# Fusing the last attention batch's finish with the first pair's FFN, and splitting the stack transfers, in a token-embedding, attention and expert-FFN kernel

**Profiler page.** The page is one execution under the profiler, slowest core; times in us unless marked ns, Lnnn a source line. Parts: engine busy times, 40 slices in busy tenths (PEclk is TensorE's granted clock), DMA queues, the critical chain, the costliest instruction groups (busy, mean ns, idle before and its releaser), DMA issues. The chain is left out here.

```text
span 948.9 us, 15011 instructions
## 1 busy us (share of the span) xinstructions
PE 827.7 (87%) x5664; PEld 328.0 (35%) x5664; DVE 552.6 (58%) x1193; ACT 462.9 (49%) x1061; POOL 131.8 (14%) x148
## 2 busy tenths in 40 slices
PE   5674899987997998799799879979998679999995
PEld 5240232342342234234223423423334134445442
DVE  5033754576876457687645767767783227565642
ACT  0010254554664455466445556646665335565653
POOL 0010100011101001110100111010010025454564
PEclk9975579998998999899999999999999579999998
DMA  8409470109436100843610060061000072918280
GB/s 149 69 34 150 86 82 1 35 3 129 88 57 83 45 1 3 120 87 67 82 47 1 2 82 1 3 82 47 3 13 2 16 166 44 183 43 168 66 167 24
DMA packets 62049, 60.03 MB, mean 63 GB/s; under 512 B 23953, under 2 KB 54297, under 8 KB 61977
## 3 DMA queue, kind: packets, MB, share of 16 engines
q1 hardware_dynamic: 61977, 59.07, 35.4%
HBM read 38.83 MB, written 2.57 MB: 44 GB/s over the span
## 5 line engine op out<-in xcount | busy, mean ns | idle before, releaser
L903 DVE TENSOR_REDUCE max_parts<-bank 128x1 f32<-128x512 f32 x512 | 331.6, 684 | 177.2 <-PE bank L1070 175.1
L825 ACT ACTIVATE probs<-bank 128x384 f32<-128x384 f32 (+1 forms) x768 | 312.4, 465 | 196.0 <-PE bank L1033 194.9
L1033 PE MATMUL bank<-q_stack,k_stack 99*128 99x384 bf16 (+1 forms) x768 | 230.6, 329 | 4.2 <-ACT probs L825 3.8
L1070 PE MATMUL bank<-k_stack,q_stack 96*128 96x512 bf16 x512 | 207.4, 408 | 15.9 <-DMA k_stack<-part 13.1
L1011 PE MATMUL bank<-probs,v_tiles 128*32 128x384 f32 (+1 forms) x1536 | 159.7, 489 | 1.7 <-ACT heads_out L810 1.6
L1033 PEld LDWEIGHTS bank<-q_stack,k_stack 99*128 99x128 bf16 x768 | 72.9, 100 | 205.6 <-ACT probs L825 154.2
L1244 ACT ACTIVATE hid<-bank,biases 128x704 f32<-128x704 f32 x96 | 77.6, 844 | 56.0 <-PE bank L1304 55.8
L1273 DVE SCALAR_TENSOR_TENSOR prod<-bank,biases,cwb 128x352 f32<-128x352 f32 x96 | 55.4, 580 | 60.6 <-PE bank L1289 56.0
L1231 POOL TENSOR_TENSOR acc<-acc,prod 128x352 f32<-128x352 f32 x84 | 78.2, 932 | 59.7 <-DVE prod L1273 55.7
L784 POOL TENSOR_TENSOR part<-qk_rest,part 128x352 bf16<-128x352 f32 x24 | 20.4, 852 | 422.0 <-DVE part L951 422.0
L1047 PE MATMUL bank<-x,tok_m 128*64 128x512 f32 x256 | 69.0, 637 | 8.0 <-DMA text_in<-in_txt 8.0
(11 more groups left out here) (146 smaller groups left out, 612.7 us busy)
## 6 DMA issues: line engine op xcount, KB each, us to landing
cwb<-gates_by_expert SPq DMA_DIRECT2D x24, 704.0 KB, 12.7
x<-in_x SPq DMA_DIRECT2D x64, 256.0 KB, 9.1
q_stack<-part SPq DMA_DIRECT2D x48, 132.0 KB, 5.9
k_stack<-part SPq DMA_DIRECT2D x48, 132.0 KB, 6.4
h_res<-h_new SPq DMA_DIRECT2D x4, 528.0 KB, 3.0
recip<-recip_rows SPq DMA_DIRECT2D x32, 66.0 KB, 2.5
h_all<-h_res SPq DMA_DIRECT2D x4, 528.0 KB, 3.0
out<-outs SPq DMA_DIRECT2D x16, 128.0 KB, 2.4
```

Source lines behind the costliest of these rows:

```text
L825: nc.scalar.activation(probs[:, group % 3, h, 0:n], src, ACT.Exp, scale=SCALE).then_inc(exp_done, 1)
L903: nc.vector.tensor_reduce(max_parts[:, c, H * j + h, i % 2:i % 2 + 1], src[:, :], AX.X, ALU.max)\
L1033: last = nc.tensor.matmul(bank[:, 0:n], ks[par][0:ROWS + 3, h, P * kt:P * kt + P], qs[par][0:ROWS + 3, h, QC[qc]], start=True, stop=True)
L1070: last = nc.tensor.matmul(bank[:, :], queries(h, j), ks[par][0:ROWS, h, HALF * (i % 2):HALF * (i % 2) + HALF], start=True, stop=True)
```

**Timings so far.**

| what | value |
|---|---|
| median of 3 runs (lowest, highest) | 956.65 us (951.9, 962.88) |
| profiled execution: time, span | 950.68 us, 948.9 us |
| PE / DVE / ACT / POOL busy | 87% / 58% / 49% / 14% |
| spans of slots 1 to 7 | 71.4, 95.9, 71.4, 95.9, 71.0, 69.1, 70.8 us |
| PE's waits for the shift DMA, slots 1 to 7 | 5.4, 4.2, 5.5, 4.9, 4.2, 4.9, 0 us |
| granted clock, 556-564, 564-570, 570-590, 590-611.5 us | 1.00, 0.65, 0.94, 1.00 |
| granted clock, 740-750, 751.4-760.7, 766.2-778, 778-785 us | 0.50, 0.61, 0.71, 1.00 |
| DMA moved in 766.2-778 us | 238 GB/s |

**Computes.**

```python
h = tokenise(x, W)                      # patches of 16, rfft, weights: 64 x 16 = 1024 tokens
h = concatenate([h, txt], axis=1)       # and 32 tokens of text: L = 1056
h = h + attention(layernorm(h))         # 4 heads of 16, softmax over all tokens, projection and bias
h = h + ffn(layernorm(h))
def ffn(x):                             # 8 experts, all computed, two of them gated in per token
    cw = top-2 of softmax(x @ gate_w + gate_b), zero elsewhere
    return sum over e of cw[:, e] * (gelu(x @ w1[e] + b1[e]) @ w2[e] + b2[e])
```

**Change tried.** The two blocks become one. The first pair's gates (`cwb`) lie in memory whose earlier tiles are dead during slot 7, and their six loads are issued as soon as that pair's gates are stored, ahead of the last batch's denominators. The last batch's reciprocal, normalise and finish steps run among products 0 to 14 of the first pair. The norm steps of the first pair in slot 7 come two to seven units earlier. In every slot the first six stack DMAs are placed at unit 1, between the denominators' first move (unit 0) and the two later ones (now unit 2), and the other six at unit 3.

```diff
-AT_STACK = [3, 12]
+AT_SPREAD = [0, 2, 2]
+AT_STACK = [1, 3]
...
-            if u == 0 and "finish" in stages:
-                for i in range(3):
+            for i in range(3):
+                if "finish" in stages and u == AT_SPREAD[i]:
                     order.append(("spread", i, b - 1, 1 - par, q, g))
...
-        FIRST_NORM = dict(zip([52, 54, 56, 59, 60, 61, 62, 63, 66, 68, 70, 73, 75, 77, 79, 81, 83, 85, 88],
+        FIRST_NORM = dict(zip([50, 51, 52, 54, 55, 56, 57, 58, 60, 62, 64, 66, 68, 70, 72, 74, 76, 78, 81],
...
-            for stage, i in (("spread", 0), ("recip", 0), ("spread", 1), ("spread", 2)):
-                side(stage, i, 7, 1, 3, g7)
-            for i in range(USES["finish"]):
-                side("normalise", i, 7, 1, 3, g_epilogue)
-                side("finish", i, 7, 1, 3, g_epilogue)
...
+        AT_CLOSE = {0: ("recip", 0), 2: ("normalise", 0), 3: ("normalise", 1), 4: ("normalise", 2),
+                    10: ("finish", 0), 12: ("finish", 1), 14: ("finish", 2)}
+        def run_phase2(eng, product, norm_step, fold_step, close_step=None, norm_first=False):
+            for p in range(PAIRS):
+                for m in range(PER_PAIR):
+                    c, e = divmod(m, E)
+                    if not norm_first:
+                        product(p, c, e)
+                    if p + 1 < PAIRS:
+                        for name, i in AT_NORM.get(m, []):
+                            norm_step(eng, name, i, p + 1)
+                    if p == 0 and m in AT_CLOSE and close_step:
+                        close_step(*AT_CLOSE[m], B - 1, 1, PAIRS - 1, g_epilogue)
+                    if norm_first:
+                        product(p, c, e)
+                    if p > 0 and m in AT_FOLD:
+                        fold_step(p - 1, AT_FOLD.index(m))
...
+                load_gates(0)
+                for i in range(3):
+                    side("spread", i, B - 1, 1, PAIRS - 1, g_epilogue)
+                for p in range(PAIRS):
+                    if p == 0:
+                        side("finish", USES["finish"] - 1, B - 1, 1, PAIRS - 1, g_epilogue)
+                    else:
+                        store(p - 1)
+                    if p + 1 < PAIRS:
+                        store_gates(sp, p + 1)
+                        load_gates(p + 1)
```

More of the change, by code:

```diff
@@ L235, in build, with sbe @@
         zeroed = sem("zeroed")
-        phase1 = ExitStack()
+        ot = [sb(f"heads_out{i}", [P, L]) for i in range(2)]
+        den = sb("den", [P, H * L // P])
+        recip = sb("recip", [P, L])
+        on = sb("on", [P, L])
+        phase1, early = ExitStack(), ExitStack()
         def sb1(name, shape, dt=F32):
             return phase1.enter_context(nc.sbuf_tensor(name, shape, dt))
[L242 to L248, removed]
+        def sbe(name, shape, dt=F32):
+            return early.enter_context(nc.sbuf_tensor(name, shape, dt, side="right"))
+        qk_part = [sbe(f"part{i}", [P, L], BF16) for i in range(3)]
+        xt = [sbe(f"x{i}", [P, NPATCH + 1, 4, V]) for i in range(2)]
+        text_in = sbe("text_in", [TXT, 2, D])
+        h_new = sbe("h_new", [P, L])
+        qk_rest = sbe("qk_rest", [P, L])
+        qs = [sb_(f"q_stack{i}", [P, H, LP], BF16) for i, sb_ in enumerate((sbe, sb1))]
+        ks = [sb_(f"k_stack{i}", [P, H, LP], BF16) for i, sb_ in enumerate((sbe, sb1))]
         v_tiles = [sb1(f"v_tiles{i}", [P, KT, H, 32]) for i in range(2)]
@@ L262, in build @@
         probs_tail = [sb1(f"probs_tail{i}", [P, WQ]) for i in range(NCH)]
[L263 to L266, removed]
+        phase1.close()
+        early.close()
+        N_HID, N_PROD, FOLDS, STORES, LAG = 4, 2, 3, 5, 2
+        cwb = [ctx.enter_context(nc.sbuf_tensor(f"cwb{i}", [P, E, L], F32, side="right")) for i in range(2)]
+        hid = sb("hid", [P, N_HID, 2, CH])
+        prod = sb("prod", [P, N_PROD, CH])
+        acc = [sb(f"acc{i}", [P, L]) for i in range(2)]
+        outs = [sb(f"outs{i}", [P, KT, 2, D]) for i in range(2)]
+        out_tail = [sb(f"out_tail{i}", [TXT, 2, D]) for i in range(2)]
         g_values0 = USES["tokenise"] + USES["project"]
@@ L406, in step_bank @@
         def step_bank(i, g):
-            return banks[(g + i) % 8] if in_prologue(g) else banks[i] if in_epilogue(g) else side_bank
+            return banks[(g + i) % 8] if in_prologue(g) else banks[6] if in_epilogue(g) else side_bank
         def all_free(i, g):
-            return in_prologue(g) and g + i in (1, 2, 4, 5, 8, 9, 11, 12) or in_epilogue(g) and i in (1, 2)
+            return in_prologue(g) and g + i in (1, 2, 4, 5, 8, 9, 11, 12)
         def full(eng, i, g):
@@ L616, in norm_tensor @@
                 if i == 0:
-                    if isinstance(p, int) and p == 0:
+                    if p == 0:
                         pe.wait_ge(max_done, MAXU * B)
+                    elif p == 1:
+                        pe.wait_ge(side_free, g_epilogue)
                     pe.wait_ge(h_stored, 16 * (p + 1))
@@ L682, in load_ffn @@
             eng.dma_start(w2_sb[:, :, :], w2.rearrange("e n c -> n e c")).then_inc(ffn_loaded, 16)
+        AT_NORM = {}
+        for m, step in zip([0, 1, 2, 3, 4, 4, 5, 5, 6, 7, 8, 9, 10, 11, 12, 13, 14, 15, 16], NORM):
+            AT_NORM.setdefault(m, []).append(step)
+        AT_FOLD = [4, 9, 12]
+        AT_CLOSE = {0: ("recip", 0), 2: ("normalise", 0), 3: ("normalise", 1), 4: ("normalise", 2),
[15 more added lines that the diff above has]
+                        fold_step(p - 1, AT_FOLD.index(m))
         with nc.Block() as block:
@@ L773, in _, with load_gates, store @@
                            lambda eng, name, i, p: store_gates(sp, p) if name == "turn" else None)
-                sp.wait_ge(ffn_loaded, 16 * N_FFN)
+                def load_gates(p):
+                    at_least(sp, y_read, PER_PAIR * (p - 1))
+                    for c in range(NCH):
+                        for bp in range(2):
+                            src = cw_dram.rearrange("e (b l) -> b e l", b=B)[2 * p + bp, :, chunk[c]]
+                            sp.dma_start(cwb[p % 2][D * bp:D * bp + D, :, chunk[c]],
+                                         src.unsqueeze(0).broadcast_to([D, E, CH])).then_inc(cw_loaded[p % 2][c], 16)
+                def store(p):
+                    sp.wait_ge(out_read, FOLDS * (p + 1))
+                    for bp in range(2):
+                        rows = out[2 * p + bp, 0:IMG, :].rearrange("(v t o) c -> o v t c", t=KT, o=2)
+                        for o in range(2):
+                            sp.dma_start(rows[o], outs[p % 2][V * o:V * o + V, :, bp, :]).then_inc(out_stored, 16)
+                    sp.dma_start(out[2 * p:2 * p + 2, IMG:L, :].rearrange("b t c -> t b c"), out_tail[p % 2][:, :, :])\
+                      .then_inc(out_stored, 16)
+                load_gates(0)
+                for i in range(3):
+                    side("spread", i, B - 1, 1, PAIRS - 1, g_epilogue)
+                for p in range(PAIRS):
+                    if p == 0:
+                        side("finish", USES["finish"] - 1, B - 1, 1, PAIRS - 1, g_epilogue)
[4 more added lines that the diff above has]
+                        load_gates(p + 1)
+                store(PAIRS - 1)
+                sp.wait_ge(out_stored, 16 * STORES * PAIRS)
             @block.gpsimd
@@ L793, in _, with product @@
                 run_phase1(nc.gpsimd, lambda b, par, u, g: None, side, lambda b, par: None)
+                def product(p, c, e):
+                    n = PER_PAIR * p + E * c + e
+                    dst = acc[p % 2][:, chunk[c]]
+                    if (c, e) == (0, 0):
+                        at_least(pool, out_full, FOLDS * (p - 1))
+                    pool.wait_ge(y_read, n + 1)
+                    if e > 0:
+                        pool.wait_ge(summed, n)
+                    nc.gpsimd.tensor_tensor(dst, h2_all[:, p, chunk[c]] if e == 0 else dst, prod[:, n % N_PROD, :],
+                                            ALU.add).then_inc(summed, 1)
+                run_phase2(nc.gpsimd, product, lambda eng, name, i, p: None, lambda p, i: None, side)
             @block.scalar
@@ L858, in _, with product, evacuate_out @@
                 run_phase1(nc.scalar, attend_unit, side, lambda b, par: evacuate_o(b, par, NCH - 1), norm_scalar)
+                def product(p, c, e):
+                    n = PER_PAIR * p + E * c + e
+                    act.wait_ge(hid_full, n + 1)
+                    at_least(act, y_full, n - N_HID + 1)
+                    first = 2 * (n % 2)
+                    nc.scalar.activation(hid[:, n % N_HID, :, :], psum[:, first:first + 2, 0:CH], ACT.Gelu,
+                                         bias=b1_sb[:, e:e + 1]).then_inc(gelu_done, 1)
+                def evacuate_out(p, i):
+                    act.wait_ge(out_full, FOLDS * p + i + 1)
+                    at_least(act, out_stored, 16 * STORES * (p - 1))
+                    if i < 2:
```

(57 more changed lines are left out.)

**After the run.** New time over old: 0.9507, so faster.

The changed kernel takes 911.75 us (906.6 to 927.5) against 956.99 us before: a ratio of 0.9507, with a 95% interval of 0.942 to 0.9595. The run of 927.5 us was in a slower state, which the ratio leaves out, and as it was the one first profiled, the lines here are of a second profile of the same kernel, 906.08 us with a span of 904.3 us.

A forecast was written before the change was run, and what follows sets the result against it. TensorE was taken to bound most of the kernel, with the change acting where it stands still. The terms summed as 956.65 - 25 - 7 - 9 = 915.65 us; predicted 916 us, range 902 to 933.

The forecast's parts named there:

- The shift waits: Slots 1 to 6, second chunk's first unit: six TensorE waits for the shift DMA, 29.1 us, shrink to 0.6 us each; 25 us gone.
- The bad case: Shift still lands behind the stack's second half, saving nothing, and VectorE, blocked on denominators, delays the FFN: about 962 us.
- The clock behind the waits: Slots 1 to 6: clock falls to 0.65 during a wait and stays short behind it; 1.2 us per slot, 7 us saved.
- The end: Last slot to FFN: first product near 765 instead of 776 us, 11 us sooner, about 2 given back; 9 us remain.

**Why the prediction came out right.**

The forecast was 916 us in a range of 902 to 933; the kernel took 911.75 us, against 956.99 us before. The main cause is the one it named: in slots 1 to 6 the shift DMA, which TensorE needs for a chunk's first unit, was issued and landed behind twelve stack DMAs of the same queue. With the stack's steps moved alone the kernel took 918.74 us against 953.94 us, 35 us, where the whole change gained 45. Point by point:

- **The shift waits.** The forecast took 25 us off, all but 0.6 us of each of the six waits, with the shift landing about when its unit comes, near 22 us into slot 5. The waits were 29.1 us and went to nothing; the unit ran 22.4 us into the slot without a wait, so the 0.6 us was not needed. The bad case, a shift still held by the second half of the stack, did not come: in slot 5 that half was issued by 531.75 us, and the shift left at 532.74, 0.3 us behind the maxima. That the order in the queue is the cause, and not an earlier stack, is shown by a kernel that sends nothing earlier but half of the stack behind the shift, with the split that overwrites the stack's source moved later in slots 1, 3 and 5: 913.21 us against 957.08 us. Its slots 2, 4 and 6, where the split did not move, got shorter just as well (89.3, 89.0 and 61.3 us against 95.9, 95.9 and 69.1). The Trainium skill, "DMA: Bandwidth & Descriptors", section "Queues, rings and completion order", says that each of a queue's rings takes its descriptors in order. By that rule the shift moves behind the stack's data; the trace of the kernel before agrees, with the shift issued at 559.30 us, right behind the last stack DMA, and TensorE resuming at 567.25.
- **The clock behind the waits.** The forecast took off 7 us, 1.2 us for each slot. The mechanism was right and the size too small. Slots 1 to 6 got 39.4 us shorter; less the 29.1 us of waits this leaves 10.3 us. TensorE's busy time in them for the same matmuls fell from 431.8 to 418.2 us, in slot 5 from 64.70 to 62.33 us with a mean clock of 0.95 before and 1.00 after. The 0.65 that the forecast put "during a wait" is the mean of 564 to 570 us, wait and what follows: from 562 to 567 us, mostly wait, the mean was 0.88, and from 567 to 575 us, with TensorE at work again, 0.65.
- **The end.** The forecast took off 9 us: the first product of the FFN 11 us sooner, and 2 us given back. This term was too large. The product came 18.0 us after the last batch's denominators were sent instead of 24.1, so 6.1 us sooner, and the end got 4.2 us shorter by the two traces. In the profiles of four kernels with the old end it took 197.0 to 199.2 us; with the new end it took 192.8 us in the whole change and 194.4 with the stack's steps put back. (By time, the fused end with the stack's steps put back gained 7.6 us, 946.32 us against 953.94 us, with an interval of 4.4 to 11.7 us, which does not exclude 9.) The wait was the one foreseen, VectorE's reciprocal held by denominators behind 4.2 MB of gates, but the forecast had it over about 12 us after they were sent, from 238 GB/s. That rate was the mean of a stretch which begins with another, faster transfer: in the kernel before, the gates alone moved at 221 GB/s from 778 to 785 us, and in the changed kernel at 200 to 203. The reciprocal ran 17.7 us after the denominators were sent, and TensorE stood 7.8 us and came out at half clock. That VectorE's place in line is what held the first product, and not the gates or TensorE, is shown by moving the reciprocal from product 0 to 7: the product came after 6.5 us, and the kernel took 900.96 us.
- **The sum.** Two errors of size met: the slots gave 39.4 us where 32 were forecast, the end 4.2 us where 9 were. The rest of the two traces, slot 7 and what precedes slot 1, gave 1.1 us where nothing was forecast. That the errors had opposite signs is luck, and it makes the total, 41 us forecast against 45 measured, closer than its terms.

**What to carry to other kernels.**

A small DMA on the critical path pays for everything issued ahead of it in its queue, so look at what was issued in the microseconds before it, and put bulk transfers where their distance to it is larger than their data takes; or behind it, if whoever refills their source can wait. When work is overlapped with a transfer, an in-order engine must not meet the instruction that waits for that transfer before the work it could do meanwhile: here, with the reciprocal seven products later, VectorE's first product came 6.5 us after the denominators were sent instead of 18.0, and the median was 6 to 11 us lower. And price a stall of TensorE with the clock behind it: here 10.3 us came on top of 29.1 us of waits.

**What the runs showed of the hardware that was not expected.**

Stands of only 2.1 to 2.5 us in TensorE could be followed by a low clock. In the kernel that differed from the one before only by sending half of the stack behind the shift, TensorE stood 2.5 us in slot 1, until 236 us; the clock was 0.50 from 239 to 243 us and 0.72 in the mean of 234 to 246 us. The mean clock of slot 1 was 0.95 there, the same as in the kernel before with its stand of 5.4 us. Two windows of the kernel before, around the wait of slot 5 (us, busy of each engine, granted clock, DMA share, GB/s):

```profile
562.00:567.00 5.00, 1.01 (x10) 0.16 (x8) 1.18 (x2) 0.54 (x2) 0.00 (x0) 0.88 0.75 77
567.00:575.00 8.00, 7.75 (x28) 2.20 (x29) 2.65 (x4) 2.32 (x6) 0.00 (x0) 0.65 0.00 0
```

From 562 to 567 us, most of it wait, the mean clock was still 0.88; it was low behind the wait (0.65 with TensorE busy 7.75 of 8 us).

Not every short stand was followed by a fall. In slot 7 of the kernel with the reciprocal later TensorE stood 2.1 us until 673.8 us and 1.5 us until 684.4 us, and the clock stayed at 1.00 from 666 to 687 us; with the whole change, after the same stand of 2.1 us until 675.1 us, the clock was 1.00 until 683 us, 0.61 from 683 to 686 us and 0.50 from 686 to 689 us. And in slot 4, after the same stand of 1.5 us, the kernel before kept its clock, while in the one with half of the stack behind the shift it fell to half clock and stayed there:

```profile
527.00:531.00 4.00, 2.53 (x47) 1.55 (x43) 3.64 (x12) 1.05 (x3) 0.00 (x0) 1.00 0.00 0
531.00:535.00 4.00, 4.00 (x45) 1.62 (x44) 2.55 (x7) 2.24 (x7) 0.00 (x0) 1.00 0.03 8
```

```profile
511.00:515.00 4.00, 2.53 (x33) 1.04 (x30) 3.60 (x11) 1.51 (x4) 0.00 (x0) 0.90 0.00 0
515.00:519.00 4.00, 4.00 (x28) 1.74 (x25) 1.15 (x2) 0.72 (x3) 0.00 (x0) 0.50 0.03 8
```

The first two lines are of the kernel before, the other two of the one with half of the stack behind the shift. TensorE was busy 2.53 of the 4 us around the stand in both.

The Trainium skill, "TensorE: Matmul & The Clock Gate", section "Part 1: The HAM clock gate (the "warmup" mystery)", gives the clock two states, half and full, and says that they are set by how busy TensorE has been. The traces agree on the two states: stretches of 4 us are at 0.50, at 1.00, or between the two where the level changes. On what sets them they agree for the long waits, all six of which in the kernel before (4.2 to 5.5 us) were followed by a low clock, but not throughout: from 515 to 539 us in the second kernel above the clock was 0.50 with TensorE busy all the time.

Such long stretches at half clock, this one and another from 199 to 211 us in the kernel with the stack early alone, come and go between kernels that have the same steps there. The second made slot 0 end 6.4 us later, so they can account for a part of the spread of about 1% in the times. What makes them last stays open.
